# Layer norms of a four-block network: means subtracted beside the root's chain, split input loads, first layers ahead of the gates

**Profiler page.** One profiled execution on the slowest core, in us unless ns is written; L12 is line 12 of the kernel. 1 busy time (PEld: TensorE's weight loads), 2 busy tenths in 40 slices (PEclk: granted clock), 3 DMA queues, 4 the chain that ended last, 5 costly groups with the idle time before them and its releaser, 6 DMA issues. The chain is left out here.

```text
span 435.7 us, 8999 instructions
## 1 busy us (share of the span) xinstructions
PE 353.7 (81%) x3356; PEld 202.1 (46%) x3356; DVE 371.5 (85%) x1293; ACT 212.7 (49%) x396; POOL 118.4 (27%) x126
## 2 busy tenths in 40 slices
PE   7989988889987677999999779911889688189994
PEld 3356433435774333666665455700334231046663
DVE  3987879799997886999999888788876977788997
ACT  2583454313103245888878563400355343049993
POOL 4000020200000003888888660000000017404542
PEclk9998999989998889999999999975899885589998
DMA  8900000000000000000000000000000001000000
GB/s 328 406 12 2 2 2 0 4 0 2 0 0 2 1 2 0 2 4 2 3 2 2 2 2 2 2 0 0 1 2 0 1 5 28 19 2 2 14 15 24
DMA packets 2938, 9.73 MB, mean 22 GB/s; under 512 B 592, under 2 KB 1232, under 8 KB 2768
## 3 DMA queue, kind: packets, MB, share of 16 engines
q1 hardware_dynamic: 1376, 5.23, 3.1%
q10 hardware_dynamic: 1008, 3.42, 1.9%
q0 software_dynamic: 512, 0.53, 0.5%
HBM read 8.63 MB, written 0.52 MB: 21 GB/s over the span
## 5 line engine op out<-in xcount | busy, mean ns | idle before, releaser
L365 POOL TENSOR_TENSOR kvx_mem<-kvx_mem 128x512 f16<-128x512 f32 x64 | 74.1, 1160 | 101.9 <-ACT kvx_mem L500 101.9
L1415 PE MATMUL bank<-xs 128*128 128x512 f16 x185 | 51.8, 440 | 35.8 <-DVE bst L686 34.3
L1509 PE MATMUL bank<-w_high,kvx_mem 128*128 128x64 f16 x768 | 60.0, 193 | 4.3 <-POOL kvx_mem L365 1.6
L1509 PEld LDWEIGHTS bank<-w_high,kvx_mem 128*128 128x128 f16 x768 | 52.6, 98 | 16.4 <-POOL kvx_mem L375 3.4
L1509 PE MATMUL bank<-w_low,kvx_mem 128*128 128x64 f16 x768 | 59.8, 193 | 0.0
L1478 PE MATMUL bank<-xs,w_high 128*128 128x512 f16 x128 | 49.1, 384 | 8.7 <-DVE kvx_mem L1020 8.3
L1509 PEld LDWEIGHTS bank<-w_low,kvx_mem 128*128 128x128 f16 x768 | 49.2, 98 | 7.3
L495 ACT ACTIVATE kvx_mem<-bank 128x512 f32<-128x512 f32 x64 | 38.1, 596 | 24.7 <-PE bank L1479 24.7
L1415 PEld LDWEIGHTS bank<-xs 128*128 128x128 f16 x185 | 19.7, 111 | 64.4 <-DVE bst L686 36.0
L1479 PE MATMUL bank<-xs,w_low 128*128 128x512 f16 x128 | 48.9, 382 | 0.0
L1020 DVE SCALAR_TENSOR_TENSOR kvx_mem<-kvx_mem,bank 128x512 f32<-128x512 f32 x64 | 43.6, 683 | 5.2 <-ACT kvx_mem L495 4.1
(11 more groups left out here) (340 smaller groups left out, 736.4 us busy)
## 6 DMA issues: line engine op xcount, KB each, us to landing
kvx_mem<-in_m SPq DMA_DIRECT2D x1, 2560.0 KB, 13.8
pack_l<-in_l ACTq DMA_DIRECT2D x1, 898.5 KB, 18.8
kvx_mem<-in_m SPq DMA_DIRECT2D x1, 768.0 KB, 18.6
pack_c<-in_c ACTq DMA_DIRECT2D x1, 648.0 KB, 5.8
pack_l<-in_l SPq DMA_DIRECT2D x1, 586.5 KB, 15.5
pack_x<-in_x SPq DMA_DIRECT2D x1, 512.0 KB, 5.6
pack_half<-in_half ACTq DMA_DIRECT2D x1, 512.0 KB, 7.8
pack_c<-in_c ACTq DMA_DIRECT2D x1, 512.0 KB, 14.1
```

The source lines that it names most:

```text
L365: nc.gpsimd.tensor_tensor(gl[:, n % DEPTH, :], gw[:, n % DEPTH, :], gh[:, n % DEPTH, :], ALU.subtract).then_inc(S["unit_low_pool"], 1)
L1415: T.matmul(bank[unused][:, :], xs[:, 0:P], xs[:, 0:512], start=True, stop=True)
L1509: mm = T.matmul(out_bank[:, at + 64 * t:at + 64 * t + 64], part[:, n % DEPTH, P * t:P * t + P], w[f"w2_{m}"][:, 64 * un:64 * un + 64], sta ...
```

**Starting point.**

| what | value |
|---|---|
| median of 3 runs | 440.03 us |
| the profiled execution's own time | 437.54 us |
| its span | 435.7 us |
| TensorE matmuls busy | 353.7 us (81%) |
| VectorE busy | 371.5 us (85%), 1293 instructions |
| ScalarE busy | 212.7 us (49%) |
| GpSimd busy | 118.4 us (27%) |
| mean granted TensorE clock | 0.917 |
| instructions that subtract and scale a tile (line 712) | 96, 23.2 us, mean 317 ns |
| their share of the chain that ended last | 2.5% |

**Reference program.**

```python
x = x + _L0_conv_ref(_ln_c(x), ...)      # gated linear attention by heads, batch norm
t = t + _L0_ffn_ref(_ln_t(t), ...)       # MoE, 8 experts, gelu, top 2
x = x + _L1_conv_ref(_ln_c(x), ...)      # dilated 3x3 attention, mixing of 4 groups (fc_w), projection
t = t + _L1_ffn_ref(_ln_t(t), ...)       # MoE, 16 experts, silu(h1) * h2
x = x + _L2_conv_ref(_ln_c(x), ...)      # 3x3 convolution, coefficients by Sinkhorn
t = t + _L2_ffn_ref(_ln_t(t), ...)       # MoE, 8 experts, gelu, top 2
x = x + _L3_conv_ref(_ln_c(x), ...)      # nearest of 256 codes
t = t + _L3_ffn_ref(_ln_t(t), ...)       # MoE, 8 experts, gelu

def _ln_t(v, eps=1e-05):                 # _ln_c is the same over the channels, eps 1e-06
    m = jnp.mean(v, axis=-1, keepdims=True)
    s = jnp.var(v, axis=-1, keepdims=True)
    return (v - m) / jnp.sqrt(s + eps)
```

**Patch.**

- Norm: the mean (kept as twice its value) is subtracted by VectorE tile by tile, one tile behind each of six steps of the chain, and the tiles that are left in one instruction; then four instructions of four tiles each multiply by the root.
- Start: the input and the first pack of constants each come by two transfers with a semaphore each, the identity and the first weights first; statistics and transposes of the first half wait for its transfer; nine warming matmuls instead of fifteen.
- MoE 0 and 2: the first layers of units 0 to 7 instead of 0 to 3 are issued ahead of the units, in place of eighteen warming matmuls; ScalarE applies gelu to units 0 to 3 ahead of its copy of the gates; first layers run six units ahead instead of two.
- MoE 0: mixing and projection weights, a bias and sums for later blocks are prepared by VectorE before the logits, before the spread gates and before the first unit, instead of between units 4 and 9.

```diff
@@ -26,7 +26,7 @@
     "x": [("xT", P, NT * C)],
-    "c0": [("wqkv", P, 256), ("bqkv", P, 256), ("ident", P, P), ("headmask", P, 128),
+    "c0": [("ident", P, P), ("wqkv", P, 256), ("bqkv", P, 256), ("headmask", P, 128),
            ("headmean", P, P), ("blockmask", P, 16), ("wf", P, 64), ("bf", P, 64), ("bng", P, 64), ("bnb", P, 64),
@@ -44,6 +44,7 @@
 }
+FIRST = P + 256
 STAGED = ("m0", "m1", "m2", "m3")
@@ -305,7 +306,9 @@
         def _(sp):
-            for pk in ("x", "r", "m1", "l2", "m3"):
+            sp.dma_start(packs["x"][:, 0:HALF * C], dram["x"][:, 0:HALF * C]).then_inc(S["x_half"], 16)
+            sp.dma_start(packs["x"][:, HALF * C:NT * C], dram["x"][:, HALF * C:NT * C]).then_inc(loaded["x"], 16)
+            for pk in ("r", "m1", "l2", "m3"):
                 sp.dma_start(packs[pk], dram[pk]).then_inc(loaded[pk], 16)
@@ -351,10 +354,11 @@
             pool.wait_ge(S["center_set"], 3)
-            pool.wait_ge(loaded["c0"], 16)
+            pool.wait_ge(S["c0_first"], 16)
             nc.gpsimd.tensor_tensor(center[:, :], center[:, :], K["ident"], ALU.add).then_inc(S["center_set"], 1)
...
                 .then_inc(S["negid_set"], 1)
+            pool.wait_ge(loaded["c0"], 16)
             nc.gpsimd.tensor_tensor(mask4[:, :], K["headmask"][:, 0:64], K["headmask"][:, 64:128], ALU.add)\
@@ -398,7 +402,9 @@
         def _(act):
-            for pk in ("c0", "half", "c1", "m0", "l1", "m2", "w2"):
+            act.dma_start(packs["c0"][:, 0:FIRST], dram["c0"][:, 0:FIRST]).then_inc(S["c0_first"], 16)
+            act.dma_start(packs["c0"][:, FIRST:], dram["c0"][:, FIRST:]).then_inc(loaded["c0"], 16)
+            for pk in ("half", "c1", "m0", "l1", "m2", "w2"):
                 act.dma_start(packs[pk], dram[pk]).then_inc(loaded[pk], 16)
@@ -447,10 +453,6 @@
                 load_table(ACT.Silu if cfg["swiglu"] else ACT.Gelu)
-                if m in SPREAD:
-                    act.wait_ge(S["comb_T"], 2 * SPREAD.index(m) + 1)
-                    nc.scalar.activation(cT[0:2 * E, 0:1024], bank[4][0:2 * E, :].bitcast(fp16), ACT.Copy)\
-                        .then_inc(S["comb_act"], 1)
                 N = chunks * units[m]
@@ -472,8 +474,13 @@
                                              scale=1 / WSCALE).then_inc(S["act_out"], 1)
-                        if k >= 7 and k % units[m] == 3:
-                            copy_out(m, k // units[m] - 1)
+                        if k == 3:
+                            act.wait_ge(S["comb_T"], 2 * SPREAD.index(m) + 1)
+                            nc.scalar.activation(cT[0:2 * E, 0:1024], bank[4][0:2 * E, :].bitcast(fp16), ACT.Copy)\
+                                .then_inc(S["comb_act"], 1)
+                        if k >= 9 and k % units[m] == 1:
+                            copy_out(m, (k - 9) // units[m])
+                    copy_out(m, chunks - 2)
                     if m == 0:
@@ -688,31 +695,51 @@
-            def norm_factor(x0, x1, eps):
+            def norm_factor(x0, x1, eps, src=None, shared=0):
...
                 y, q, tmp, part = rstd[:, t], veps[:, t], seed[:, t].bitcast(fp32), step_part[:, t]
+                left = list(range(x0, x1 - shared)) if src is not None else []
+                def centre(tiles):
+                    s, e = tiles[0], tiles[-1] + 1
+                    return V.scalar_tensor_tensor(xn[:, s:e, :], bc(mean[:, s:e], C), -0.5, src[:, s:e, :],
+                                                  ALU.mult, ALU.add)
+                def beside(ins, tiles=1):
+                    steps[0] += 1
+                    ins.then_inc(S["vec_step"], 1)
+                    if left:
+                        centre(left[:tiles])
+                        del left[:tiles]
+                    dve.wait_ge(S["vec_step"], steps[0])
+                steps[0] += 2
+                V.tensor_tensor(gap[:, t], st[:, :, 1], st[:, :, 4], ALU.subtract).then_inc(S["vec_step"], 1)
+                last = V.tensor_tensor(mean[:, t], st[:, :, 1], st[:, :, 4], ALU.add)
+                last.then_inc(S["vec_step"], 1)
+                issue(V.tensor_tensor(q, st[:, :, 2], st[:, :, 5], ALU.add), 2)
+                seq(V.scalar_tensor_tensor(gap[:, t], gap[:, t], C / 4, gap[:, t], ALU.mult, ALU.mult))
+                beside(V.scalar_tensor_tensor(q, q, C * eps, gap[:, t], ALU.add, ALU.add))
+                beside(V.tensor_scalar(y.bitcast(i32), q.bitcast(i32), -0.5, float(ROOT_SEED + (3 << 23)),
+                                       ALU.mult, ALU.add))
+                beside(V.scalar_tensor_tensor(tmp, y, ROOT_SCALE / C, y, ALU.mult, ALU.mult))
+                beside(V.tensor_tensor(tmp, tmp, q, ALU.mult))
                 steps[0] += 1
-                V.tensor_tensor(gap[:, t], st[:, :, 1], st[:, :, 4], ALU.subtract).then_inc(S["vec_step"], 1)
-                issue(V.tensor_tensor(q, st[:, :, 2], st[:, :, 5], ALU.add), 1)
-                steps[0] += 1
-                V.scalar_tensor_tensor(gap[:, t], gap[:, t], C / 4, gap[:, t], ALU.mult, ALU.mult)\
-                    .then_inc(S["vec_step"], 1)
-                issue(V.tensor_tensor(mean[:, t], st[:, :, 1], st[:, :, 4], ALU.add), 1)
-                seq(V.scalar_tensor_tensor(q, q, C * eps, gap[:, t], ALU.add, ALU.add))
-                steps[0] += 1
-                V.tensor_scalar(y.bitcast(i32), q.bitcast(i32), -0.5, float(ROOT_SEED + (3 << 23)), ALU.mult, ALU.add)\
-                    .then_inc(S["vec_step"], 1)
-                issue(V.tensor_scalar_mul(mean[:, t], mean[:, t], 0.5), 1)
-                root_from(y, q, ROOT_SCALE / C, tmp, part)
-            def normed_tiles(src, x0, x1):
-                for x in range(x0, x1):
-                    last = V.tensor_scalar(xn[:, x, :], src[:, x, :], mean[:, x:x + 1], rstd[:, x:x + 1],
-                                           ALU.subtract, ALU.mult)
-                    if x % 4 == 3:
-                        last.then_inc(S["src_ready"], 1)
+                V.scalar_tensor_tensor(part, tmp, ROOT_A, tmp, ALU.add, ALU.mult).then_inc(S["vec_step"], 1)
+                issue(V.scalar_tensor_tensor(tmp, tmp, ROOT_D, tmp, ALU.add, ALU.mult), 1)
+                beside(V.scalar_tensor_tensor(part, part, ROOT_B, y, ALU.add, ALU.mult))
+                beside(V.scalar_tensor_tensor(y, tmp, ROOT_E, part, ALU.add, ALU.mult), tiles=1)
+                if left:
+                    seq(centre(left))
+            def scaled(x0, x1):
+                for x in range(x0, x1, 4):
+                    V.tensor_tensor(xn[:, x:x + 4, :], xn[:, x:x + 4, :], bc(rstd[:, x:x + 4], C), ALU.mult)\
+                        .then_inc(S["src_ready"], 1)
@@ -727,7 +754,6 @@
                 elif step == 9:
-                    V.tensor_scalar_mul(mean[:, t], mean[:, t], 0.5)
                     last = V.scalar_tensor_tensor(gap[:, t], gap[:, t], C / 4, gap[:, t], ALU.mult, ALU.mult)
@@ -745,8 +771,11 @@
                     last = V.scalar_tensor_tensor(y, tmp, ROOT_E, part, ALU.add, ALU.mult)
+                elif step < 19:
+                    x = slice(4 * (step - 17), 4 * (step - 17) + 4)
+                    last = V.scalar_tensor_tensor(xn[:, x, :], bc(mean[:, x], C), -0.5, res[:, x, :], ALU.mult, ALU.add)
                 else:
-                    normed_tiles(res, 4 * (step - 17), 4 * (step - 17) + 4)
+                    scaled(4 * (step - 19), 4 * (step - 19) + 4)
                     return
@@ -761,8 +790,8 @@
                 tile_stats(src, x0, NT, signal=True)
-                norm_factor(x0, NT, eps)
-                normed_tiles(src, x0, NT)
+                norm_factor(x0, NT, eps, src)
+                scaled(x0, NT)
                 if s == 6:
@@ -781,6 +810,9 @@
                 D = [[a[:, t] for a in rm] for t in halves]
+                if m == 0:
+                    phi_sums()
+                    last_bias()
                 dve.wait_ge(S["logits_out"], m + 1)
@@ -858,6 +890,8 @@
                         .then_inc(S["b2_ready"], 1)
+                if m == 0:
+                    mix_weights()
                 dve.wait_ge(S["comb_T"], 2 * SPREAD.index(m) + 2)
@@ -876,6 +910,8 @@
                 U, N = units[m], chunks * units[m]
+                if m == 0:
+                    projection_weights()
@@ -907,14 +943,6 @@
                         add_skip(3)
-                    if m == 0 and k == 4:
-                        mix_weights()
-                    if m == 0 and k == 6:
-                        projection_weights()
-                    if m == 0 and k == 8:
-                        last_bias()
-                    if m == 0 and k == 9:
-                        phi_sums()
                     if k == 11:
@@ -929,8 +957,8 @@
                 if m == 2:
-                    early_norm(17)
-                    early_norm(18)
+                    for step in range(17, 21):
+                        early_norm(step)
                 residual(2)
@@ -1031,14 +1059,14 @@
                         early_norm(k - LAG - U - 2)
```

(40 more changed lines are left out.)

**Estimate beforehand.** VectorE was taken to bound the kernel where the change acts. Norms 6.4, gelu MoEs 2.5 and 3, and start 1.5 us sum to 13.4 us, cut to 12.5 for seams: 427.5 us forecast, range 422 to 433.5.

**Effect.** New time over old: 0.9848, so faster.

The changed kernel takes 433.26 us (median of 4 runs, 432.25 to 434.13), the kernel before in the same comparison 439.94 us (439.56 to 440.19): a ratio of 0.9848, with a 95% interval of 0.9821 to 0.9875. That is 6.7 us faster, inside the range of 422 to 433.5 us by 0.2 us, and a little over half of the 12.5 us that were forecast. The profiled execution took 432.25 us.

A forecast was written before the change was run, and what follows sets the result against it.

The forecast's parts named there:

- The norms: All norms: six tiles centred beside the root's chain; 1.2 us saved per full norm, about 6.4 us together.
- The start: Kernel start: half of the statistics ahead of the full input and six fewer warming matmuls bring 1.5 us.
- The gelu loops: Units of the gelu MoEs: with first layers ahead, VectorE's own work, some 16 of 19.5 us, leaves 2.5 us to win.
- The preparation: MoE 0: 4 us of weight preparation leave the units, its first product is delayed some 1 us; 3 us net.
- The rival: Gelu MoE units: without warming matmuls TensorE's clock halves, pairs take twice as long; 444 us, chance of slower 0.03.

**Why the prediction was right in its direction and held only half of its gain.**

**The main cause.** Norms, start and MoE 1 win some 10.5 us, and the new order inside the two gelu MoEs, which was to add 5.5 us, takes about 4 us back. With that order alone undone the kernel took 429.23 us and, in a second comparison, 429.03 us, against 433.26 us for the changed kernel. Within the order it is the place of the weight preparation. Two kernels with the first layers and warming matmuls as before, run beside each other, differ in it alone: 433.02 us (431.71 to 434.06) with the preparation in front of the units, 429.03 us (428.49 to 429.51) with it between them. With the new first layers the comparison leans the same way without settling it: 429.81 us with the preparation between the units (ratio interval 0.972 to 0.9844, against 0.9821 to 0.9875 for the changed kernel). Only about 1 us of the 4 is seen where the preparation stands. Inside the two gelu MoEs the changed kernel's trace is as long as that with the order undone (29.38 and 27.82 us against 29.32 and 27.77, from logits to the last product); what is lost shows elsewhere, in stretches at the low clock (below), and why they come is open.

**The norms: right.** The step said that six tiles subtracted beside the root's chain are nearly free, and gave 1.2 us for each full norm and 0.65 us for a half one. The four full norms measure 1.24, 1.23, 1.24 and 1.26 us, from the first step of the root's chain to the low parts, the half norm before the code search 0.69 us. The instruction of the ten remaining tiles and one tile beside it took 0.95 us. With all norms undone the kernel took 438.29 us, so they carry about 5 us of the result, with what goes with them in MoE 1. Not all reached the end: in MoE 0 the low parts were ready 2.68 us earlier than before and the logits only 2.06 us, as sixteen warming matmuls, begun 2.1 us earlier than before (44.41 against 46.55), still stood in front of TensorE's transposes.

**The start: right.** 1.5 us were given; VectorE's first product came 1.48 us earlier (9.63 against 11.11). The end that the step read for the fifteen warming matmuls, 8.7 us, is nearer to the start of what follows them (8.72); their row ends at 8.88.

**The gelu loops: the step that failed.** It said that VectorE's own work, about 16 us of 19.5, would bound the units once the first layers stood ahead, and gave 2.5 us for MoE 2. The loop of MoE 2 (first product to end of the last) went from 19.42 to 18.49 us. VectorE's own work in it had been 14.8 us, not 16; TensorE's matmuls were busy for 18.36 of the 19.42 us, an upper bound, as they overlap. VectorE waits as before, 0.8 to 1.1 us for two units, only no longer for ScalarE's gelu but for TensorE's spreading of the gates: two banks of gates pass to and fro between product and spreading, and in a round TensorE also has first layers (0.87 us for two units) and second layers (1.08 us) to do. Even after the last first layer it stands 0.8 us waiting for a product before it can spread the next gates.

The 0.93 us that were won in the loop were lost in front of it. There TensorE stood idle for 1.68 us after the first layers, waiting for gelu, and then 1.07 us for the gates, and the granted clock was 0.57 from 315 to 319 us, which holds a stretch at the lower of its two levels, 1.2 GHz. Turning the gates took 1.87 us where it had been 1.06. This loss doesn't belong to the order as such. With the same order in MoE 2, the same idle times and a clock of 1.00, the kernel with the preparation back between the units turned the gates in 1.06 us, and MoE 2 took 26.48 us from logits to the last product, against 27.82 for the changed kernel and 27.85 for the kernel before. So the order is worth 1.4 us in MoE 2 where the low clock misses it, of 2.5 forecast, and nothing where it doesn't. With twelve warming matmuls put back into those waits MoE 2 took 26.49 us and the kernel 431.16 us, but as the clock can stay up without them, their effect is not shown. The Trainium skill, page "TensorE: Matmul & The Clock Gate", section "What's actually happening", says that the low clock is the default and that activity releases it. The traces fit that rule only in part: idle time of 1.68 us stood before the fall here, and before a stretch at 1.00 in the other kernel.

**The preparation: the term that was mis-sized.** The step gave 4 us of VectorE's time leaving the units of MoE 0 against 1 us of delay in front. The delay measured 2.45 us (logits 2.06 us earlier than before, first product 0.39 us later), and what left the units brought little: with the preparation back in them the last product of MoE 0 ended at 80.37 us, with it outside at 80.19 us. With the old first layers it even cost to have it outside: MoE 0 then took 30.25 us from logits to the last product, against 29.32. In the units it had filled waits of VectorE. In front it stood between the gates and their copy, and it met GpSimd, which begins to scale and split two weights at the same signal. Four of its instructions took 2.47 us, where they had taken 0.90 us between the units. With GpSimd started later they took 0.91 us, and the instructions that then ran beside GpSimd were slow instead (1.18 us for one that takes 0.19), so that the kernel took 432.57 us, no measurable gain. The Trainium skill, page "GPSIMD Engine Reference", section "Specifications", says that GpSimd shares its interfaces to on-chip memory with VectorE, with contention for instructions with two inputs there or in a two-port mode. The trace agrees: beside the later GpSimd work, two products of 512 columns that read one of their inputs from a bank took 1.27 us together, as without it (1.28). The slow instruction of 1.18 us has a single input, and no run shows whether it ran in such a mode.

**MoE 1: not in the prediction.** From its logits to its last product it wins 2.15 us (98.31 to 96.16). Before, VectorE came to the low parts of the next norm ahead of ScalarE's high parts, which ScalarE writes only after the silu of a later unit, and waited 0.94 and 0.86 us. The change needs two more steps and puts the low parts two units later, and the waits are gone. With them two units earlier again the waits were back, MoE 1 took 3.0 us longer, and the kernel 434.22 us against 433.26, in intervals that just overlap.

**Stretches at the low clock: not in the prediction, except as the rival.** The rival (without warming matmuls the clock falls in the units, every pair takes twice as long, 444 us) named the right thing at the wrong size and place: in the changed kernel's trace the units of MoE 0 from 63 us on and those of MoE 2 keep 1.00, and the low clock falls on single places. The eight warming matmuls after MoE 0 took 3.14 us instead of 1.90, and the fourteen before the convolution 4.79 instead of 3.18; they stand in the way of real work, and 1.24 and 1.61 us of what had been won went there. The first units of MoE 1 (164 to 170 us) ran at 0.72, where the kernel before had 1.00. In other traces such a stretch falls on the units of MoE 0: with the low parts in MoE 1 two units earlier, which changes nothing in MoE 0, they ran at 0.76 from 63 to 67 us, and MoE 0 took 30.32 us instead of 29.38. How much of the 4 us such places can be, two traces of one kernel (the order undone) show. Of the 3.3 us between them (spans 430.6 and 427.3), the two series of warming matmuls make 3.1 us and MoE 1, whose first units ran at 0.72 in the slower one, 1.3 us; about 1 us net went the other way, 0.6 of it ahead of the first logits.

**What stays open.** On the spot, in MoE 0, the preparation in front of the units costs 0.9 us with the old first layers (30.25 us against 29.32) and nothing with the new ones (29.38 against 29.56). The rest of its 4.0 and 3.4 us is seen only as such stretches in the profiled executions, and the order undone can show them too (1 of 9 executions took 432.43 us, the others up to 430.36). Why they come was not settled: not why the changed kernel's mean granted clock is 0.906 to 0.91 in all four executions, where the order undone has 0.918 to 0.921, and not why the order costs nothing beside the old norms (1.8 us won in all with the norms undone, against 1.5 for the start). A shift of a microsecond or two seems to move work into or out of them, and no run here sets that shift by itself.

**What to carry to other kernels.**

Work of an engine that waits in every round of a loop is nearly free where it is; before it is moved out, compare it with the waits of the loop, and look at what stands at the new place: what comes right behind it, and which engine that shares memory with it starts at the same signal. Count the gain of a longer lead only up to the next hand-over of the same round. Before you call a stretch slower by its order, compare the granted clock of the same stretch: one order of MoE 2 took 26.48 us at 1.00 and 27.82 us with a place at 0.57. A fixed series of warming matmuls on the path takes longer at the low clock (1.90 or 3.14 us for eight), and so decides whether what was won in front of it arrives.

**What the runs showed of the hardware that had not been expected.**

- GpSimd at work slows VectorE's small instructions several times over, including a scaling with one tensor input: 0.19 to 1.18 us for 128 x 64 elements, 0.45 to 1.03 us for a pair on 64 partitions. Reductions of the same size beside it kept their 0.22 us.
- Executions of one kernel differ by more than many changes win: 428.02 to 432.43 us and 426.94 to 432.81 us. In two traces of one kernel the difference lay where the granted clock was 0.66, 0.67 or 0.72 in one and 1.00 in the other.
- The same idle time of TensorE did not always bring the low clock: behind 1.68 us of waiting in MoE 2 it was 0.57 in one kernel, and behind 1.67 us 1.00 in another.
